# Forming the gates of seven pairs of endings together in a three-product graph kernel

## The chip, the cores and the metric

The kernel runs on one core of one Trainium2 chip. The metric is the device time of one execution in microseconds. The chip's engines are named as in the profile: PE is TensorE's matmul, PEld its weight load, DVE is VectorE, ACT is ScalarE, SP is the engine that issues the transfers.

## The reference

A two-layer graph network over 8192 nodes with 64 channels each. The adjacency matrix `adj` (8192 x 8192, 32-bit floats) is multiplied three times with a matrix of 64 columns, and each product needs the result of the one before.

```
h = max(layernorm(x), 0)
x = x + (adj @ h) @ weight                     # first product
h = max(layernorm(x), 0)
h = relu(ggc(h, adj, W1, wih1, ...))           # second product
x = x + relu(ggc(h, adj, W2, wih2, ...))       # third product

def ggc(x, adj, W, wih, whh, bih, bhh):
    m = adj @ (x @ W)
    gi, gh = m @ wih.T + bih, x @ whh.T + bhh  # each split into r, z, n
    r, z = sigmoid(i_r + h_r), sigmoid(i_z + h_z)
    n = tanh(i_n + r * h_n)
    return (1 - z) * n + z * x
```

## The kernel before

`adj` is cut into 16 x 16 blocks of 512 x 512 (1 MB each). PE multiplies a block with the 64 columns of one product (a single use: four matmuls of 128 x 64 weights and 512 columns, two of which run side by side in the two column halves of the array) or of two products at once (a double use). A 32-bit matmul is two instructions in the trace. SP brings the blocks into 13 slots, in the order in which they are used first. The results of a row of blocks are summed in one of four PSUM banks (`acc`). When PE turns to another row, the group of uses is closed and DVE adds the bank to the row's sums in `part` (`flush`, lines 596 and 605).

When the last block of a row of the second or third product is done, the row has an ending, numbered e in order of time: 0 to 15 are those of the second product, 16 to 31 those of rows 0 to 15 of the third. An ending of the third product runs through these steps:

- `flush` on DVE, which ends the row's sum (`g_sum`).
- `gates` on PE: the reset gate's matmuls (line 826) and the update gate's (line 828), each 128 x 64 weights on 256 columns for both sides of the output, then the two parts of the new state (line 832) as four matmuls in tiles of 64 x 64. They write the PSUM tensor `ps`: bank 0 holds reset and update, bank 1 the state's part, bank 2 the sum's part. PE waits for the ending before it: `g_arg` (its argument has been read) and `g_z` (its update gate has been read).
- `reset` on ACT (line 473) into the single buffer `r`; it waits for the argument of the ending before. `update` on ACT (lines 480, 481): z and 1 - z.
- `argument` on DVE (lines 686, 689) from both parts of the new state and r; `tanh` on ACT (line 485).
- `keep` on DVE (line 703): z times the old state. `state` on DVE (lines 709, 714, 722): the new state, added to x. SP then stores the row, in the order of the endings.

The order of all steps on PE, DVE and ACT is written by a planner (`Plan`) when the kernel is built. It walks through the uses with its own units for each step, and each engine executes its list in that order. The units that matter at the end of the kernel are these:

```
US = {"double": 3.46, "single": 1.74, ... "gates": 1.55,
      "back": 0.45, "flush": 0.75, ... "reset": 0.5, "argument": 0.95,
      "update": 0.95, "keep": 0.95, "tanh": 0.5, "state": 0.95, ... "hop": 0.2, ...
```

A step on PE comes before the next use if it is due, that is if its inputs are there by the planner's clock (`due`). The gates also need `gates_free`: the ending before has its argument and update gate behind it. A flush of an ending takes two of its units. The list of uses ends with `[("A3", i, k) for i in range(NB) for k in (1, 0) if k <= i]`: for each row of the third product the blocks of columns 1 and 0. So all sixteen endings of the third product lie in the last 80 us, one for every two single uses. In the order that this gives, two endings' gates come with one use between them, then three uses follow: gates 18, use, gates 19, three uses, gates 20, and so on. Behind the last use come gates 30 and gates 31.

Of the kernel before, what the change touches and what calls it, by code (L numbers as in the profile page):

```python
# [10 lines left out]
B = 512  # L11
# [6 lines left out]
HOLDS = 5  # L18
SUMS = 3
SQUARE = 32  # L20


BACKS = 4
# [10 lines left out]
class Plan:  # L34
# [8 lines left out]
    def __init__(self):  # L43
        self.order = {"pe": [], "dve": [], "act": []}
        self.uses, self.loads, self.groups, self.gates = [], [], [], []
        self.free = {"pe": US["begin"], "dve": 0.0, "act": 0.0}
        self.bank_free = [0.0] * BANKS
        self.slot_free = [0.0] * SLOTS
        self.slot_loads = [0] * SLOTS
        self.slot_last = [None] * SLOTS  # L50
        self.dma = US["inputs"]
        self.gates_free = 0.0
        self.issued = self.stated = 0
        self.known = {2: {}, 3: {}}
        self.held = {}
        self.joins = {}
        self.left = Counter({(p, r): NB for p in (1, 2, 3) for r in range(NB)})
        self.coming, self.steps, self.number = [], [], 0
        self.run()
# [36 lines left out]
    def do_step(self, at, stage, arg):  # L96
        self.order["pe"].append((stage, arg))
        self.free["pe"] = at + US[stage]
        after = self.free["pe"] + US["hop"]
        if stage == "project":  # L100
            def known(at):
                self.known[2][arg] = at
                self.later(at + US["rest"] * (arg == NB - 1), "dve", "lay", arg, US["lay"],
                           lambda at: self.later(at, "act", "laid", arg, US["laid"]))

            def h(at):
                self.later(at, "dve", "h", arg, US["h"], known)

            self.later(after, "dve", "norm", arg, US["norm"], lambda at: self.later(at, "act", "root", arg, US["root"], h))
        elif stage == "back":  # L110
            self.later(after, "act", "y3", arg, US["y3"], lambda at: self.opened(arg, at))
        else:
            self.issued += 1
            product, row = self.gates[arg]

            def state(at):
                self.stated += 1
                if product == 2:
                    self.later(at, "act", "halves", arg, US["halves"])
                    if sum(p == 2 for p, _ in self.gates[:arg]) < BACKS:  # L120
                        self.step(at, "back", arg)
                    else:
                        self.gates_free = at
                        self.later(at, "dve", "unturn", arg, US["unturn"], lambda at: self.later(
                            at, "act", "spread", arg, US["spread"], lambda at: self.opened(arg, at, free=False)))

            def update(at):
                done.append(at)
                self.gates_free = max(done) if product == 3 and len(done) == 2 else NEVER
                self.later(at, "dve", "keep", arg, US["keep"])  # L130

            def tanh(at):
                done.append(at)
                self.gates_free = max(done) if product == 3 and len(done) == 2 else NEVER
                self.later(at, "act", "tanh", arg, US["tanh"],
                           lambda at: self.later(at, "dve", "state", arg, US["state"] + 0.45 * (product == 3), state))

            done = []
            self.gates_free = NEVER
            self.later(after - 0.3, "act", "update", arg, US["update"], update)  # L140
            self.later(after - 0.5, "act", "reset", arg, US["reset"],
                       lambda at: self.later(at, "dve", "argument", arg, US["argument"], tanh))
# [70 lines left out]
    def run(self):  # L213
        todo = []
        for r in range(NB):
            column = [("D1", i, r - 1) for i in range(r + 1, NB) if r]
            todo += column * (r <= 2) + [("A1", r, k) for k in range(NB - 1, r - 1, -1)] + [("D1", r, r - 1)] * (r > 0)
            todo += [("B", r, r)] + column * (r > 2)
        for r in range(NB - 1, -1, -1):
            todo += [("D3", r, k) for k in range(NB - 1, r, -1)]  # L220
            todo += [("A3", i, r + 1 + (r < 2)) for i in range(r + 1 + (r < 2), NB) if r != 1]
        todo += [("A3", i, k) for i in range(NB) for k in (1, 0) if k <= i]

        def due():
            found = [x for x in self.steps if x[0] <= self.free["pe"] and (x[2] != "gates" or self.gates_free <= self.free["pe"])]
            return min(found) if found else None

        while todo or self.coming or self.steps:
            now = self.free["pe"]
            self.advance(now)  # L230
            if step := due():
                self.steps.remove(step)
                self.do_step(now, *step[2:])
                continue
            if use := next((x for x in todo if self.ready(*x) <= now), None):
                todo.remove(use)
                self.use(*use, hold=use[0] == "A1" and use[1] == use[2])
                continue
            early = next((x for x in todo if x[0] == "D3" and self.ready("B", *x[1:]) <= now), None)
            if early:  # L240
                _, row, k = early
                todo.remove(early)
                todo.insert(next(n for n, x in enumerate(todo) if x[0] == "A3" and x[2] == k), ("A3", row, k))
                self.use("B", row, k, hold=len(self.held) < HOLDS)
                continue
            self.close()
            waits = [x[0] for x in self.steps] + [at for of in self.known.values() for at in of.values()]
            waits += [self.gates_free] + [x[0] for x in self.coming[:1]]
            self.free["pe"] = min((x for x in waits if now < x < NEVER), default=now)


def build(nc, blocks, x, consts_in_, staged_in, out):
# [16 lines left out]
    with ctx:  # L269
# [50 lines left out]
        ps_x = ps[:, 3, :B // 2]  # L320
        ps_f = ps[:, 0, :]
        SIDES = (slice(0, C), slice(C, P))
        SQUARES = [slice(i, i + SQUARE) for i in range(0, P, SQUARE)]

        def piece(ap, s):
# [2 lines left out]
        def packed(ap):  # L328
            return ap.rearrange("p (c n) -> p c n", n=P)
# [98 lines left out]
        def _(act):  # L428
# [40 lines left out]
            def reset(e):  # L469
                act.wait_ge(g_reset, e + 1)  # L470
                if e:
                    act.wait_ge(g_arg, e)
                nc.scalar.activation(r[:, :], ps_r, ACT.Sigmoid, bias=bias[:, GATES[e][0] - 2, 0:1]).then_inc(g_r, 1)  # L473

            def update(e):
                layer = GATES[e][0] - 2
                act.wait_ge(g_reset, e + 1)
                if e >= 2:
                    act.wait_ge(g_state, e - 1)
                nc.scalar.activation(z[e % 2][:, :], ps_z, ACT.Sigmoid, bias=bias[:, layer, 1:2])  # L480
                nc.scalar.activation(z_off[e % 2][:, :], ps_z, ACT.Sigmoid, bias=bias[:, layer, 2:3], scale=-1.0).then_inc(g_z, 1)  # L481

# [47 lines left out]
        def _(dve):  # L530
# [149 lines left out]
            def argument(e):  # L680
                bias_nh = bias[:, GATES[e][0] - 2, 4:5]
                dve.wait_ge(g_r, e + 1)
                dve.wait_ge(g_new, e + 1)
                if e >= 2:
                    dve.wait_ge(g_state, e - 1)
                nc.vector.scalar_tensor_tensor(out=n[e % 2][:, :], in0=ps_nh, scalar=bias_nh, in1=r[:, :],  # L686
                                               op0=ALU.add, op1=ALU.mult).then_inc(g_step, 1)
                dve.wait_ge(g_step, STEPS_TO["argument", e])
                nc.vector.tensor_tensor(n[e % 2][:, :], n[e % 2][:, :], ps_ni, ALU.add).then_inc(g_arg, 1)  # L689

            def keep(e):
                product, row = GATES[e]
# [58 lines left out]
        def _(pe):  # L751
# [59 lines left out]
            def gates(e):  # L811
# [7 lines left out]
                pe.wait_ge(g_sum, e + 1)  # L819
                if e == 0:  # L820
                    pe.wait_ge(weights_ready, 1)
                if e:
                    pe.wait_ge(g_arg, e)
                    pe.wait_ge(g_z, e)
                for s, side in enumerate(SIDES):
                    nc.tensor.matmul(packed(ps_r[side, :]), w[:, :C], piece(sums, s), start=True, stop=True)  # L826
                for s, side in enumerate(SIDES):
                    last = nc.tensor.matmul(packed(ps_z[side, :]), w[:, C:2 * C], piece(sums, s), start=True, stop=True)  # L828
                last.then_inc(g_reset, 1)
                for s, side in enumerate(SIDES):  # L830
                    for of, to in ((of_state, ps_nh), (of_sum, ps_ni)):
                        last = nc.tensor.matmul(packed(to[side, :]), w[of, 2 * C:], piece(sums[of, :], s), start=True, stop=True)  # L832
                last.then_inc(g_new, 1)

            def back(e):
                pe.wait_ge(g_state, e + 1)
# [62 lines left out]
```

## Time and profile before

| | |
|---|---|
| median of 3 runs | 1415.44 us (1415.3 to 1416.05) |
| the profiled execution | 1414.99 us |
| its span, first to last instruction | 1413.2 us |
| granted TensorE clock, mean | 1.000 |
| PE busy | 1385.4 us (98%) |
| DVE busy | 547.5 us (39%) |
| ACT busy | 229.1 us (16%) |
| transfers | 557.45 MB, mean 394 GB/s |

The span is what the trace covers; 1.8 us of the execution lie around it. The shares are averages over the whole kernel; a stage is read from the table by stage and the timeline.

### The profile page before, as it was taken

The numbers are of one execution on the slowest core, as the hardware profiler recorded it, in microseconds if no ns is written. First come the engines' busy times: TensorE is split into PE (matmuls) and PEld (weight loads), VectorE is DVE, ScalarE is ACT, GpSimd is POOL, SyncE is SP. The second block draws the span as 40 slices with busy tenths as digits, with TensorE's granted clock in tenths as the row PEclk, the third lists the DMA queues.
The fourth block names the chain that finished last, engine by engine and source line by source line (L and its number), as shares of the span: only waits on it lengthen the run. The fifth ranks groups of instructions, "written<-read, shape, count | busy, mean of one in ns | idle before, by whom it ended". The sixth has DMA issues, their size and how long they took to land.

```text
span 1413.2 us, 16886 instructions
## 1 busy us (share of the span) xinstructions
PE 1385.4 (98%) x6796; PEld 470.7 (33%) x6796; DVE 547.5 (39%) x986; ACT 229.1 (16%) x767; POOL 0.2 (0%) x4
## 2 busy tenths in 40 slices
PE   5899999999999999999999999999999999999998
PEld 1233333333333333333333333333333333333332
DVE  6222214221313322334578763431522506011888
ACT  1100101010101101112153342211201101020233
POOL 0000000000000000000000000000000000000000
PEclk9999999999999999999999999999999999999999
DMA  9999999999999999999899999999999999988994
GB/s 388 422 420 421 422 420 421 420 422 422 420 409 384 414 386 358 381 384 359 313 379 420 421 420 422 420 421 422 421 422 421 389 419 368 420 299 311 415 421 162
DMA packets 78989, 557.45 MB, mean 394 GB/s; under 512 B 8768, under 2 KB 10944, under 8 KB 11456
## 3 DMA queue, kind: packets, MB, share of 16 engines
q1 hardware_dynamic: 78912, 556.38, 97.0%
q8 instruction: 54, 0.88, 0.3%
q14 instruction: 23, 0.19, 0.0%
HBM read 554.24 MB, written 2.10 MB: 394 GB/s over the span
## 4 chain that ended last, share of the span: by engine, by line
PE 95%; DMA 4%; DVE 0%; SPq 0%; issue 0%; DVEq 0%
PE acc L792 54%; PE acc L797 38%; DMA raw<-in_blocks 4%; PE ps L832 1%; PE ps L826 1%; PE ps L828 1%; PE ps L807 0%; SPq L419 0%; DVE zh L703 0%; SPq L410 0%; PE ps L840 0%; DVE n L686 0%; DVE h_new L714 0%; DVE n L709 0%; DVE part L605 0%
## 5 line engine op out<-in xcount | busy, mean ns | idle before, releaser
L792 PE MATMUL acc<-raw,y 128*64 128x512 f32 x3536 | 767.2, 592 | 0.0
L797 PE MATMUL acc<-raw,y 128*64 128x512 f32 x2608 | 579.7, 596 | 20.8 <-DMA raw<-in_blocks 20.7
L792 PEld LDWEIGHTS acc<-raw,y 128*64 128x64 f32 x3536 | 253.5, 137 | 498.6 <-issue 498.3
L797 PEld LDWEIGHTS acc<-raw,y 128*64 128x64 f32 x2608 | 183.5, 137 | 389.1 <-issue 354.5
L596 DVE TENSOR_TENSOR part<-acc,part 64x512 f32<-64x512 f32 x192 | 131.6, 685 | 228.7 <-PE acc L797 207.3
L614 DVE TENSOR_TENSOR part<-acc,part 128x512 f32<-128x512 f32 x93 | 64.2, 692 | 174.3 <-PE acc L792 174.1
L605 DVE TENSOR_TENSOR part<-acc,part 64x512 f32<-64x512 f32 x184 | 127.3, 692 | 6.4
L597 DVE COPY part<-acc 64x512 f32<-64x512 f32 x19 | 13.0, 684 | 301.0 <-PE acc L792 296.7
L446 ACT ACTIVATE st<-st 128x4 f32<-128x4 f32 x16 | 3.3, 205 | 590.3 <-DVE st L652 590.3
L473 ACT ACTIVATE r<-ps,bias 128x256 f32<-128x256 f32 x32 | 15.1, 473 | 396.1 <-PE ps L828 396.1
L466 ACT COPY x1w<-sq 32x64 f32<-32x64 f32 x256 | 62.0, 242 | 39.0 <-DVE sq L664 36.2
L500 ACT ACTIVATE y<-sq 32x64 f32<-32x64 f32 x192 | 48.7, 254 | 28.5 <-DVE sq L678 26.3
L456 ACT COPY mt<-yt 32x128 f32<-32x128 f32 x128 | 37.9, 296 | 44.5 <-DVE yt L671 43.1
L590 DVE TENSOR_TENSOR agg<-acc,part 64x256 f32<-64x256 f32 x30 | 12.5, 417 | 30.5 <-PE acc L792 30.3
L612 DVE COPY part<-acc 128x512 f32<-128x512 f32 x14 | 9.7, 692 | 37.7 <-PE acc L792 37.7
L643 DVE TENSOR_TENSOR x1w<-x1w,ps 128x256 f32<-128x256 f32 x16 | 6.7, 421 | 34.3 <-PE ps L807 34.3
L506 ACT ACTIVATE part<-h_new 64x256 f32<-64x256 f32 x32 | 13.2, 414 | 38.1 <-DVE h_new L714 37.9
L686 DVE SCALAR_TENSOR_TENSOR n<-ps,bias,r 128x256 f32<-128x256 f32 x32 | 15.5, 484 | 9.4 <-PE ps L832 5.5
L485 ACT ACTIVATE n<-n,bias 128x256 f32<-128x256 f32 x32 | 16.3, 508 | 14.6 <-DVE n L689 14.6
L481 ACT ACTIVATE z_off<-ps,bias 128x256 f32<-128x256 f32 x32 | 15.2, 474 | 0.0
L480 ACT ACTIVATE z<-ps,bias 128x256 f32<-128x256 f32 x32 | 14.9, 466 | 0.0
L714 DVE TENSOR_TENSOR h_new<-n,zh 128x256 f32<-128x256 f32 x32 | 13.6, 425 | 1.1
(63 smaller groups left out, 276.9 us busy)
## 6 DMA issues: line engine op xcount, KB each, us to landing
raw<-in_blocks SPq DMA_DIRECT2D x526, 1024.0 KB, 14.5
out_x<-x1w SPq DMA_DIRECT2D x16, 128.0 KB, 6.1
x1w<-in_x SPq DMA_DIRECT2D x1, 1024.0 KB, 7.5
x1w<-in_x SPq DMA_DIRECT2D x1, 512.0 KB, 5.5
x1w<-in_x SPq DMA_DIRECT2D x1, 384.0 KB, 3.3
mt<-in_staged SPq DMA_DIRECT2D x1, 262.0 KB, 10.2
consts<-in_consts SPq DMA_DIRECT2D x1, 256.0 KB, 12.6
x1w<-in_x SPq DMA_DIRECT2D x1, 192.0 KB, 2.4
```

What stands on the lines that cost most here:

```text
L456: last = nc.scalar.copy(to[SQUARES[h], :, at], of[at, :, h, :])
L466: last = nc.scalar.copy(to[SQUARES[2 * s + h], :, at], of[at, s, h, :, :])
L473: nc.scalar.activation(r[:, :], ps_r, ACT.Sigmoid, bias=bias[:, GATES[e][0] - 2, 0:1]).then_inc(g_r, 1)
L481: nc.scalar.activation(z_off[e % 2][:, :], ps_z, ACT.Sigmoid, bias=bias[:, layer, 2:3], scale=-1.0).then_inc(g_z, 1)
L485: nc.scalar.activation(n[e % 2][:, :], n[e % 2][:, :], ACT.Tanh, bias=bias[:, GATES[e][0] - 2, 3:4])\
L500: last = nc.scalar.activation(to[at, s, h, :, :], of[SQUARES[2 * s + h], q, :, :], ACT.Relu)
L596: return nc.vector.tensor_tensor(target(product, side), bank[side, :], part[side, row, :], ALU.add)
L605: return nc.vector.tensor_tensor(dst, bank[other, :], dst, ALU.add)
L614: last = nc.vector.tensor_tensor(part[:, row, :], bank, part[:, row, :], ALU.add)
L686: nc.vector.scalar_tensor_tensor(out=n[e % 2][:, :], in0=ps_nh, scalar=bias_nh, in1=r[:, :], op0=ALU.add, op1=ALU.mult).then_inc(g_step, 1)
L792: last = nc.tensor.matmul(bank[side, :], (y13, y2)[half][:, u["k"], kt, :], moving, start=opens and kt == 0, stop=closes and kt == KT - 1)
L797: last = nc.tensor.matmul(bank[side, :], (y13, y2)[half][:, u["k"], kt, :], moving, start=opens and kt < 2, stop=closes and kt >= KT - 2)
```

## The change

The endings 16 to 29 become seven pairs (16 and 17, ... 28 and 29); 30 and 31 stay alone. The planner starts the gates of the first of a pair only when those of the second are due too, and sets both one behind the other. On PE the reset and update gates of the first come first, then those of the second, then the four 64 x 64 matmuls of the first and the four of the second. The second's reset and update gates go to bank 3, its new state's parts to the second halves of banks 1 and 2 (`gate_banks`). The second has no wait for the first one's argument and update; `g_new` is raised by two behind both new states. `under_way` counts the endings of the third product whose gates are being read; the next gates are free when it is zero.

```diff
--- before.py
+++ after.py
@@ -20,6 +20,9 @@
 SQUARE = 32
 
 
+PAIRED = tuple(range(NB, 2 * NB - 2, 2))
+
+
 BACKS = 4
 WEIGHTS_LOAD, WEIGHTS_ROW = 150, 8
 FIRST = ((15, 16), (12, 15), (8, 12), (0, 8))
@@ -50,6 +53,7 @@
         self.slot_last = [None] * SLOTS
         self.dma = US["inputs"]
         self.gates_free = 0.0
+        self.under_way = 0
         self.issued = self.stated = 0
         self.known = {2: {}, 3: {}}
         self.held = {}
@@ -126,17 +130,23 @@
 
             def update(at):
                 done.append(at)
-                self.gates_free = max(done) if product == 3 and len(done) == 2 else NEVER
+                if product == 3 and len(done) == 2:
+                    self.under_way -= 1
+                    self.gates_free = NEVER if self.under_way else at
                 self.later(at, "dve", "keep", arg, US["keep"])
 
             def tanh(at):
                 done.append(at)
-                self.gates_free = max(done) if product == 3 and len(done) == 2 else NEVER
+                if product == 3 and len(done) == 2:
+                    self.under_way -= 1
+                    self.gates_free = NEVER if self.under_way else at
                 self.later(at, "act", "tanh", arg, US["tanh"],
                            lambda at: self.later(at, "dve", "state", arg, US["state"] + 0.45 * (product == 3), state))
 
             done = []
             self.gates_free = NEVER
+            self.under_way += product == 3
+            after += 1.3 * (arg in PAIRED)
             self.later(after - 0.3, "act", "update", arg, US["update"], update)
             self.later(after - 0.5, "act", "reset", arg, US["reset"],
                        lambda at: self.later(at, "dve", "argument", arg, US["argument"], tanh))
@@ -223,6 +233,8 @@
 
         def due():
             found = [x for x in self.steps if x[0] <= self.free["pe"] and (x[2] != "gates" or self.gates_free <= self.free["pe"])]
+            found = [x for x in found if x[2] != "gates" or x[3] not in PAIRED or any(
+                y[0] <= self.free["pe"] and y[2:] == ("gates", x[3] + 1) for y in self.steps)]
             return min(found) if found else None
 
         while todo or self.coming or self.steps:
@@ -231,6 +243,10 @@
             if step := due():
                 self.steps.remove(step)
                 self.do_step(now, *step[2:])
+                if step[2] == "gates" and step[3] in PAIRED:
+                    partner = next(x for x in self.steps if x[2:] == ("gates", step[3] + 1))
+                    self.steps.remove(partner)
+                    self.do_step(self.free["pe"], *partner[2:])
                 continue
             if use := next((x for x in todo if self.ready(*x) <= now), None):
                 todo.remove(use)
@@ -320,6 +336,13 @@
         ps_x = ps[:, 3, :B // 2]
         ps_f = ps[:, 0, :]
         SIDES = (slice(0, C), slice(C, P))
+
+        def gate_banks(e):
+
+            if e - 1 not in PAIRED:
+                return ps_r, ps_z, ps_nh, ps_ni
+            return ps[:, 3, :B // 2], ps[:, 3, B // 2:], ps[:, 1, B // 2:], ps[:, 2, B // 2:]
+
         SQUARES = [slice(i, i + SQUARE) for i in range(0, P, SQUARE)]
 
         def piece(ap, s):
@@ -470,13 +493,14 @@
                 act.wait_ge(g_reset, e + 1)
                 if e:
                     act.wait_ge(g_arg, e)
-                nc.scalar.activation(r[:, :], ps_r, ACT.Sigmoid, bias=bias[:, GATES[e][0] - 2, 0:1]).then_inc(g_r, 1)
+                nc.scalar.activation(r[:, :], gate_banks(e)[0], ACT.Sigmoid, bias=bias[:, GATES[e][0] - 2, 0:1]).then_inc(g_r, 1)
 
             def update(e):
                 layer = GATES[e][0] - 2
                 act.wait_ge(g_reset, e + 1)
                 if e >= 2:
                     act.wait_ge(g_state, e - 1)
+                ps_z = gate_banks(e)[1]
                 nc.scalar.activation(z[e % 2][:, :], ps_z, ACT.Sigmoid, bias=bias[:, layer, 1:2])
                 nc.scalar.activation(z_off[e % 2][:, :], ps_z, ACT.Sigmoid, bias=bias[:, layer, 2:3], scale=-1.0).then_inc(g_z, 1)
 
@@ -683,10 +707,10 @@
                 dve.wait_ge(g_new, e + 1)
                 if e >= 2:
                     dve.wait_ge(g_state, e - 1)
-                nc.vector.scalar_tensor_tensor(out=n[e % 2][:, :], in0=ps_nh, scalar=bias_nh, in1=r[:, :],
+                nc.vector.scalar_tensor_tensor(out=n[e % 2][:, :], in0=gate_banks(e)[2], scalar=bias_nh, in1=r[:, :],
                                                op0=ALU.add, op1=ALU.mult).then_inc(g_step, 1)
                 dve.wait_ge(g_step, STEPS_TO["argument", e])
-                nc.vector.tensor_tensor(n[e % 2][:, :], n[e % 2][:, :], ps_ni, ALU.add).then_inc(g_arg, 1)
+                nc.vector.tensor_tensor(n[e % 2][:, :], n[e % 2][:, :], gate_banks(e)[3], ALU.add).then_inc(g_arg, 1)
 
             def keep(e):
                 product, row = GATES[e]
@@ -819,18 +843,29 @@
                 pe.wait_ge(g_sum, e + 1)
                 if e == 0:
                     pe.wait_ge(weights_ready, 1)
-                if e:
-                    pe.wait_ge(g_arg, e)
-                    pe.wait_ge(g_z, e)
+                if e - 1 not in PAIRED:
+                    if e:
+                        pe.wait_ge(g_arg, e)
+                        pe.wait_ge(g_z, e)
+                ps_r, ps_z, ps_nh, ps_ni = gate_banks(e)
                 for s, side in enumerate(SIDES):
                     nc.tensor.matmul(packed(ps_r[side, :]), w[:, :C], piece(sums, s), start=True, stop=True)
                 for s, side in enumerate(SIDES):
                     last = nc.tensor.matmul(packed(ps_z[side, :]), w[:, C:2 * C], piece(sums, s), start=True, stop=True)
                 last.then_inc(g_reset, 1)
-                for s, side in enumerate(SIDES):
-                    for of, to in ((of_state, ps_nh), (of_sum, ps_ni)):
-                        last = nc.tensor.matmul(packed(to[side, :]), w[of, 2 * C:], piece(sums[of, :], s), start=True, stop=True)
-                last.then_inc(g_new, 1)
+
+                def new(ps_nh, ps_ni, sums):
+                    for s, side in enumerate(SIDES):
+                        for of, to in ((of_state, ps_nh), (of_sum, ps_ni)):
+                            last = nc.tensor.matmul(packed(to[side, :]), w[of, 2 * C:], piece(sums[of, :], s), start=True, stop=True)
+                    return last
+
+                if e - 1 in PAIRED:
+
+                    new(*gate_banks(e - 1)[2:], part[:, GATES[e - 1][1], :])
+                    new(ps_nh, ps_ni, sums).then_inc(g_new, 2)
+                elif e not in PAIRED:
+                    new(ps_nh, ps_ni, sums).then_inc(g_new, 1)
 
             def back(e):
                 pe.wait_ge(g_state, e + 1)
```

## Rows read from the trace of the kernel before

**Rows 1.** The page's first part: busy us (share of the span) and instructions per engine.
```profile
PE 1385.4 (98%) x6796; PEld 470.7 (33%) x6796; DVE 547.5 (39%) x986; ACT 229.1 (16%) x767; POOL 0.2 (0%) x4
```

**Rows 2.** Table by stage, periods of four uses: us, PE, PEld, DVE, ACT, POOL busy, clock, DMA share, GB/s.
```profile
1332.50:1342.58 10.08, 10.08 (x68) 3.71 (x66) 8.80 (x18) 3.42 (x8) 0.00 (x0) 1.00 1.01 419
...
1392.98:1403.06 10.08, 10.08 (x68) 3.71 (x66) 8.80 (x18) 3.42 (x8) 0.00 (x0) 1.00 0.08 27
```

**Rows 3.** The chain that ended last, in order of time: start, us, what.
```profile
698.33 10.30 PE acc L797 x48
...
1332.53 0.43 PE ps L826 x4
...
1333.40 0.59 PE ps L832 x8
1333.99 1.87 PE acc L797 x8
...
1397.79 5.33 PE acc L797 x24
```

**Rows 4.** Timeline of DVE in one period: start, us, line, operation, tiles [idle before, releaser].
```profile
1342.66 0.68 DVE L596 TENSOR_TENSOR part<-acc,part 64x512 f32<-64x512 f32 x1 [0.47 <-PE acc L797]
...
1344.31 0.48 DVE L686 SCALAR_TENSOR_TENSOR n<-ps,bias,r 128x256 f32<-128x256 f32 x1 [0.24 <-PE ps L832]
...
1345.29 0.86 DVE L703 TENSOR_TENSOR zh<-z,part 64x256 f32<-64x256 f32 x2
1346.17 0.43 DVE L709 TENSOR_TENSOR n<-n,z_off 128x256 f32<-128x256 f32 x1
...
1347.52 0.48 DVE L686 SCALAR_TENSOR_TENSOR n<-ps,bias,r 128x256 f32<-128x256 f32 x1
...
1349.37 0.68 DVE L596 TENSOR_TENSOR part<-acc,part 64x512 f32<-64x512 f32 x1
...
1350.93 0.42 DVE L709 TENSOR_TENSOR n<-n,z_off 128x256 f32<-128x256 f32 x1
```

**Rows 5.** Timeline of the weight loads around one ending's gates.
```profile
1342.44 0.14 PEld L826 LDWEIGHTS ps<-part,consts 128*64 128x64 f32 x2 [0.29 <-issue]
1342.66 0.36 PEld L828 LDWEIGHTS ps<-part,consts 128*64 128x64 f32 x4
1343.40 0.21 PEld L832 LDWEIGHTS ps<-part,consts 64*64 64x64 f32 x8 [0.39 <-issue]
```

**Rows 6.** Timeline of ACT behind the same ending: reset gate, second update gate.
```profile
1343.52 0.47 ACT L473 ACTIVATE r<-ps,bias 128x256 f32<-128x256 f32 x1 [4.60 <-PE ps L828]
...
1344.25 0.47 ACT L481 ACTIVATE z_off<-ps,bias 128x256 f32<-128x256 f32 x1
```

**Rows 7.** Timeline of all engines behind the last single use.
```profile
1405.31 0.42 DVE L689 TENSOR_TENSOR n<-n,ps 128x256 f32<-128x256 f32 x1
...
1406.03 0.65 PE L826 MATMUL ps<-part,consts 128*64 128x256 f32 x4 [1.48 <-DVE n L689]
...
1407.04 0.66 PE L832 MATMUL ps<-part,consts 64*64 64x256 f32 x8
...
1407.91 0.48 DVE L686 SCALAR_TENSOR_TENSOR n<-ps,bias,r 128x256 f32<-128x256 f32 x1
...
1410.68 0.42 DVE L722 SCALAR_TENSOR_TENSOR x1w<-h_new,x1w 128x256 f32<-128x256 f32 x1
```

**Rows 8.** Table by stage of the last 1.7 us, columns as in rows 2.
```profile
1411.50:1412.00 0.50, 0.00 (x0) 0.00 (x0) 0.00 (x0) 0.00 (x0) 0.00 (x0) 1.00 0.04 14
1412.00:1412.50 0.50, 0.00 (x0) 0.00 (x0) 0.00 (x0) 0.00 (x0) 0.00 (x0) 0.90 0.74 248
1412.50:1413.20 0.70, 0.00 (x0) 0.00 (x0) 0.00 (x0) 0.00 (x0) 0.00 (x0) 0.50 0.00 0
```

**Rows 9.** The single uses' line until 30 us: duration ns min/median/max, first and last start.
```profile
L797 PE MATMUL acc<-raw,y x60: 592/592/1112, 12.2 to 30.0; 128*64 128x512 f32 x60
```


## The prediction

> **What bounds the kernel now.** The page's first part [rows 1] has TensorE (PE) busy for 98% of the span and VectorE (DVE) for 39%. That average hides the stretch that the change touches. All sixteen endings of the third product lie behind 1332.5 us, and the table by stage [rows 2] shows what that stretch is: each period of 10.08 us (four single uses, two endings; seven of them, the first and the last are shown) has PE busy throughout and VectorE busy for 8.80 us. The reader is to see that here two engines are nearly full. The transfers are not a third. Their share is 1.01 in the first of these periods and 0.08 in the last, so every block has landed by about 1393, while uses go on to 1403; a PE that is 2 us earlier finds its blocks there.
>
> The chain of waits [rows 3] gives PE's prices. Six single uses in a row took 10.30, so 1.717 each. An ending's reset and update gates cost 0.43 each (four instructions). The new state's 64x64 part took 0.59 where its columns need 0.43, as the other shapes show: 0.16 for the change of shape. The single use behind it took 1.87: 0.15 for the change back.
>
> The timeline of VectorE [rows 4] gives its prices from start to start, since the gaps between its instructions count. An argument takes 0.97 (1344.31 to 1345.29), a keep 0.88, a state 1.35. An ending's flush takes 1.65 when an argument follows, 1.56 when a state follows. Two endings sum to 9.61 of the 10.08: the only slack is the 0.47 that the first row waits for PE. VectorE runs at 95% there, not at the 87% of its busy time.
>
> **The change, part by part.** *Removed on PE:* for each pair one change to 64x64 and one back, 0.16 + 0.15 = 0.32. A pair costs 10.08 - 4 x 1.717 - 0.32 = 2.90 instead of 3.21. Seven pairs are 2.2 us, and PE's last use would end at 1400.9 instead of 1403.1. No instruction is removed. The second run of 64x64 tiles has no row: it costs 0.43 if its weights are loaded under the run ahead of it, 0.59 if not. I take 0.43, because the update gates follow the reset gates, same rows of the array, at 0.43, with the loads of the ones done while the others run [rows 5]. The other end is kept for the range.
>
> The Trainium skill ("TensorE: Matmul & The Clock Gate", What overlaps and what doesn't) says that weight loads overlap matmuls in flight only when the row group differs. By that sentence the second run pays 0.16, and the sum below gains 1.0 us; the rows on the 128x64 shape are against it, none shows the 64x64 shape.
>
> *Moved:* the planner now lets an ending with an even number start only when its partner's flush is done. Its units say that a flush lands 1.9 behind the close of a group, and a single use is 1.74, so two uses must pass. Worked through, the pairs 16, 20, 24 and 28 start when the group of ending e+2 closes, 18, 22 and 26 one use later. These units set the order alone; no time below comes from them. Ending 16 had its gates at once, at 1332.53; now they start two uses later, at 1335.96, and VectorE loses that time. From there pairs follow at 2.90 + 5 x 1.717 = 11.485 and 2.90 + 3 x 1.717 = 8.05 in turn, so pair 28 starts at 1335.96 + 3 x 19.535 = 1394.57.
>
> *The later new states:* the argument of e now waits until both new states are formed: 4 x 0.43 + 0.59 + 0.43 = 2.74 behind the pair's start, and 0.21 more from PE's end to VectorE's start (1407.70 to 1407.91 [rows 7]), 2.95. For an ending alone the same sum is 2 x 0.43 + 0.59 + 0.21 = 1.66. Queued behind it on VectorE are both keeps, both states and the flushes in the planner's order. The partner's reset on ScalarE waits for this argument, since r has one buffer, and has behind it update and tanh; a reset and two updates take 1.20 [rows 6], so the partner's r is there 0.5 behind the argument, under the keep of 0.88, and nothing is late. The other banks for the partner's gates cost nothing: same instruction, same size.
>
> *VectorE step by step,* from a pair's start, with A, K, S, F for argument, keep, state, flush (F ahead of a keep has no row; I take 1.60 between 1.56 and 1.65):
> First pair: A 2.95, K, A, K, S, F, S, F, free at 12.56. The next argument is possible at 11.485 + 2.95 = 14.44: 1.9 us lost.
> Pair 18: A 2.95, K, A, F, K, S, S, F, free at 12.60, that is 4.55 behind the start of pair 20 (8.05 later). So pair 20 begins its argument at 4.55 and not at 2.95, and is done at 14.16, 0.3 ahead of the next. Pairs 22 to 26 repeat this.
> Pair 28: A 4.55, K 5.52, A 6.40, K 7.37, S 8.25, F of ending 31 9.60, S 11.16. Ending 30: A 12.51, K 13.48, S 14.36. Ending 31: A 15.71, K 16.68, S 17.56, end 18.91.
> PE's last uses end at 2.90 + 3.43 = 6.33, so VectorE has 12.6 us of work left there, where it had 8.0 before (1403.12 to 1411.10 [rows 3, 7]).
>
> *Sum:* the last state ends at 1394.57 + 18.91 = 1413.48 instead of 1411.10, **2.4 us later**; the store behind it is the same. The profiled execution was 1414.99 at a span of 1413.2 and becomes 1417.4. The median of the runs is 0.45 above it: 1415.44 + 2.4 = 1417.8. That is 0.17%; 0.2% (2.83 us) is about what a measurement of this kernel can tell from no change. In short, PE's saving arrives, and a late start of the vector chain with a longer tail takes it and as much again.
>
> Read by stage [rows 2, 4], a gain on PE meets a VectorE with 0.47 us to spare per period, and a pair wants 0.32 of it; counting PE's saving alone the kernel would take 1413.2, counting VectorE's end 1417.8. The Trainium skill ("TensorEngine Tiling (Array Packing)", PSUM Bottleneck) speaks for the second: tiling speeds up TensorE and not the evacuation of its results, which may then become the limit.
>
> **Rivals.**
> *The clock falls ahead of the last ending (slower).* PE forms ending 30 until 9.1 behind pair 28's start (its wait for the second argument ends at 7.4, 0.30 to start, 1.45 of work). Ending 31 waits for the argument of 30, at 13.45 + 0.30. PE is idle for 4.6 us. In the trace the clock was still full until 1412.0 and fell in the half microsecond behind (0.90 on average, so at about 1412.4), 4.7 us after the last matmul's end at 1407.70 [rows 7, 8]. At the lower level, 1.2 GHz (a matmul of 512 columns took up to 1112 ns at the start of the kernel against 592 [rows 9]), the 1.28 us of columns of ending 31 double; its argument starts at 16.9 instead of 15.7. Total +3.6 us, 1419.0. It decides from 0.4 us of delay on. For it: PE idles here nearly as long as it had when the clock fell in the trace. Against: that fall is the only one that can be read, and it came later.
> *The second run loads in the open (slower).* Then 0.16 less is saved in each of the six pairs ahead of pair 28, which starts 1.0 us later, and so does all behind it: +3.4 us, 1418.8. It decides from 0.07 us per pair. For it: the eight loads of the 64x64 run come in one block at its start [rows 5]. Against: the first run pays for these because the shape changes. This is what the sentence of the Trainium skill's page ("TensorE: Matmul & The Clock Gate", What overlaps and what doesn't) would bring.
> *The gain lands.* If VectorE could make up its late start, the end would move with PE: 1415.44 - 2.2 = 1413.2. Against: it has 9.61 of work for periods of 9.77.
> *The pairs form elsewhere.* If the last pair starts one use later, 1396.29, its chain runs A 2.95, K, A, F, K, S, S to 10.95 and ends at 17.35: +2.5 us, so nothing hangs on it. Worse only if PE itself has to wait for a late flush of the partner: some +4 us.
>
> **How the numbers follow.** My sum 0.60, of which one fifth reaches over 0.2%, because its own uncertainty is some 0.5 us (thirty gaps of a few hundredths, the 1.60, the 0.21). Clock 0.20, open loads 0.10, PE waiting 0.04: all slower. The gain 0.06, half of it over 0.2%. So slower 0.12 + 0.20 + 0.10 + 0.04 = 0.46, faster 0.03, same 0.51. The range reaches from the lower end of my own sum with some of the gain's side, 1416.4, to over the two slower rivals, 1419.6. Within my own sum alone it would be 1417.2 to 1418.5.
>
> **What would show it.** Right: PE's first pair starts at 1336; a use behind each pair of 1.87 and only one per pair; the second 64x64 run adds 0.43; PE's last single use ends near 1401; arguments of the even endings start 2.95 or 4.55 behind the pair; VectorE is idle for 1.9 us ahead of ending 18 and hardly again; the last state ends near 1413.5. Wrong: a pair over 3.0 us on PE; the last ending's gates at the half clock; VectorE waiting in every pair, or PE waiting for a flush ahead of 1401.

## The result and the profile after

The changed kernel takes 1418.88 us (median of 11 runs, 1418.3 to 1419.79), the kernel before 1415.65 us (11 runs). The ratio is 1.0025, 95% interval 1.0017 to 1.0032: 3.2 us slower by the medians. With seven changes of shape fewer on PE the kernel is slower by a quarter of a per cent.

The span went from 1413.2 to 1417.9. One part of this is not the change: in the changed kernel's profiled execution the first matmul starts at 13.09 and not at 12.19, and the end of row 1's sum, which the change does not touch, lies 1.4 us later. To leave that out, runs are compared below by a **stretch**: from VectorE's flush of row 1's group to the end of the last state. It is 1332.58 to 1411.10 before, 78.52 us, and 1333.96 to 1415.39 + 0.42 after, 81.85 us: 3.33 us longer. (The expectations count from the close of that group, which is 0.05 us earlier, and give 78.6 and 81.9.) VectorE's timeline has the flush before and with the change, and the chain of waits of the changed kernel has the last state's end:

```profile
1332.58 0.68 DVE L596 TENSOR_TENSOR part<-acc,part 64x512 f32<-64x512 f32 x1 [2.02 <-PE acc L797]
...
1333.96 0.68 DVE L620 TENSOR_TENSOR part<-acc,part 64x512 f32<-64x512 f32 x1 [2.02 <-PE acc L821]
...
1415.39 0.42 DVE x1w L746
```

The chain of waits of the changed kernel (start, us, what), around the first three pairs:

```profile
1337.35 0.43 PE ps L852 x4
...
1339.07 1.02 PE ps L860 x16
1340.10 8.73 PE acc L821 x40
1348.83 0.43 PE ps L852 x4
...
1351.58 5.30 PE acc L821 x24
1356.88 0.43 PE ps L852 x4
```

This answers to [rows 3]. Both new states' parts take 1.02 together: the 0.59 of [rows 3] for the first, so 0.43 for the second. Five uses behind a pair take 8.73, that is 5 x 1.717 and one change back of 0.15. From pair to pair it is 11.48 and 8.05, as worked out. PE's part came out to about a hundredth, and its last use ends 2.2 us earlier in the stretch.

The timeline of VectorE in the changed kernel, the rows behind a wait for PE from the first argument on, and one argument without one:

```profile
1340.22 0.48 DVE L710 SCALAR_TENSOR_TENSOR n<-ps,bias,r 128x256 f32<-128x256 f32 x1 [1.42 <-PE ps L860]
...
1351.72 0.48 DVE L710 SCALAR_TENSOR_TENSOR n<-ps,bias,r 128x256 f32<-128x256 f32 x1 [2.18 <-PE ps L860]
...
1361.26 0.48 DVE L710 SCALAR_TENSOR_TENSOR n<-ps,bias,r 128x256 f32<-128x256 f32 x1 [0.25 <-DVE part L629]
...
1371.25 0.48 DVE L710 SCALAR_TENSOR_TENSOR n<-ps,bias,r 128x256 f32<-128x256 f32 x1 [0.68 <-PE ps L860]
...
1390.79 0.48 DVE L710 SCALAR_TENSOR_TENSOR n<-ps,bias,r 128x256 f32<-128x256 f32 x1 [0.68 <-PE ps L860]
...
1412.61 0.48 DVE L710 SCALAR_TENSOR_TENSOR n<-ps,bias,r 128x256 f32<-128x256 f32 x1 [1.16 <-PE ps L860]
```

The kernel before waited seven times 0.47, of which [rows 4] has one. Now VectorE waits ahead of the first arguments of pairs: 1.42 at pair 16 (behind 2.02 ahead of a flush), 2.18 at pair 18, 0.68 at 22 and 26; pair 20 (and 24, 28) finds it late and waits for nothing but its own flush. The last wait, 1.16 ahead of ending 31, has another cause, which the end of the timeline and the table by stage (clock in the third column from the end) show:

```profile
1403.42 0.65 PE L852 MATMUL ps<-part,consts 128*64 128x256 f32 x4 [1.13 <-DVE n L713]
...
1409.44 1.12 PE L852 MATMUL ps<-part,consts 128*64 128x256 f32 x4 [4.34 <-DVE n L713]
...
1411.35 1.13 PE L860 MATMUL ps<-part,consts 64*64 64x256 f32 x8
```

```profile
1405.10:1407.00 1.90, 0.00 (x0) 0.00 (x0) 1.72 (x4) 0.84 (x2) 0.00 (x0) 1.00 0.20 69
1407.00:1408.00 1.00, 0.00 (x0) 0.00 (x0) 0.93 (x3) 0.00 (x0) 0.00 (x0) 0.85 0.00 0
1408.00:1408.50 0.50, 0.00 (x0) 0.00 (x0) 0.47 (x2) 0.00 (x0) 0.00 (x0) 0.50 0.00 0
...
1409.44:1412.50 3.06, 3.04 (x16) 1.13 (x16) 1.90 (x5) 1.33 (x4) 0.00 (x0) 0.50 0.08 26
```

PE idles for 4.34 us ahead of ending 31. Its clock is full until 1407, falls within the next microsecond (0.85 on average), and all gates of ending 31 run at 0.50, the 1.2 GHz level: 1.12 where [rows 7] have 0.65.

### The profile page after: what moved, and what is told of

Same layout as the page of the kernel before. It is cut to its first block, busy times and chain, and to the rows that moved or that the text cites. A ratio compares the mean times of both kernels' runs of the same rounds, so it can differ in the third digit from the quotient of the medians.

```text
span 1417.9 us, 16879 instructions
## 1 busy us (share of the span) xinstructions
PE 1385.2 (98%) x6796; PEld 472.6 (33%) x6796; DVE 546.7 (39%) x986; ACT 228.8 (16%) x767; POOL 0.2 (0%) x4
## 4 chain that ended last, share of the span: by engine, by line
PE 94%; DMA 4%; DVE 1%; SPq 0%; issue 0%; DVEq 0%
PE acc L816 54%; PE acc L821 37%; DMA raw<-in_blocks 4%; PE ps L860 1%; PE ps L852 1%; PE ps L854 1%; PE ps L831 0%; SPq L442 0%; DVE zh L727 0%; DVE n L710 0%; DVE h_new L738 0%; DVE part L629 0%; DVE n L733 0%; DVE part L620 0%; SPq L433 0%
## 5 line engine op out<-in xcount | busy, mean ns | idle before, releaser
L852 PE MATMUL ps<-part,consts 128*64 128x256 f32 x64 | 10.2, 397 | 5.5 <-DVE n L713 5.5
```

## The experiments

All runs, with the stretch of the profiled execution (the flush's start, the last state's end) and the ratio of the times to the kernel before on the same chip. The medians are of 11 executions, of 5 for after_split, 10 for after_last and 9 for after_six:

| run | flush starts, last state ends | stretch | median, us | ratio, 95% interval |
|---|---|---|---|---|
| before | 1332.58, 1411.10 | 78.52 | 1415.65 | |
| changed | 1333.96, 1415.81 | 81.85 | 1418.88 | 1.0025 (1.0017 to 1.0032) |
| after_warm | 1333.42, 1414.56 | 81.14 | 1418.1 | 1.0017 (1.0008 to 1.0026) |
| after_warm2 | 1333.35, 1413.96 | 80.61 | 1417.77 | 1.0015 (1.0006 to 1.0024) |
| after_split | 1333.30, 1417.02 | 83.72 | 1420.92 | 1.0035 (1.0023 to 1.0048) |
| after_one | 1333.04, 1411.27 | 78.23 | 1415.36 | 0.9997 (0.9988 to 1.0006) |
| after_last | 1333.56, 1415.76 | 82.20 | 1419.38 | 1.0027 (1.0017 to 1.0036) |
| after_six | 1332.95, 1416.04 | 83.09 | 1419.39 | 1.0026 (1.0016 to 1.0035) |
| before_late | 1333.41, 1411.95 | 78.54 | 1415.84 | 1.0002 (0.9993 to 1.0011) |
| before_nokeep | 1333.63, 1411.70 | 78.07 | 1415.27 | 0.9996 (0.9987 to 1.0005) |
| after_nokeep | 1333.74, 1412.99 | 79.25 | 1415.89 | 1.0002 (0.9993 to 1.001) |
| before_half | 1332.33, 1410.53 | 78.20 | 1415.68 | 1.0001 (0.9992 to 1.001) |
| after_half | 1333.34, 1413.98 | 80.64 | 1417.72 | 1.0014 (1.0005 to 1.0023) |
| after_one_half | 1333.27, 1411.18 | 77.91 | 1415.31 | 0.9995 (0.9986 to 1.0004) |

**Theory A:** the stretch ends when VectorE ends; what it idles among the pairs is lost unless later periods have room to give it back, and the fallen clock comes on top. **Rivals:** B, the clock is the whole loss; C, each pair costs its share; D, the last pair alone is the loss.

### The clock: work for PE in its last gap

The changed kernel, with matmuls between the gates of 30 and 31 that write a bank nobody reads any more (one single use; in the second run the loop over `kt` goes round twice):

```diff
+            def warm():
+                g = len(GROUPS) - BANKS
+                pe.wait_ge(flushed, g + 1)
+                for kt in range(KT):
+                    side = SIDES[kt % 2]
+                    nc.tensor.matmul(acc[side, g % BANKS, :], y13[:, 0, kt, :], raw[:, LOADS[-1]["slot"], kt, :],
+                                     start=True, stop=True)
...
                 elif stage == "gates":
+                    if arg == 2 * NB - 1:
+                        warm()
                     gates(arg)
```

> PE works through one extra single use (four matmuls into a bank that nobody reads any more) between the gates of 30 and of 31. The stretch counted from the close of row 1's group to the end of the last state was 78.6 us before and 81.9 us with the change. Theory A (VectorE's idle time sets the end, and the fallen clock adds about 0.9 us to it): the last gates run at the full clock, 81.0 us, a run of about 1418.0. Rival B (the fallen clock is the whole loss, VectorE would have caught up): 76.4 us, about 1413.4. If the clock costs nothing: 81.9 us.

In the profiled execution one use did not keep the clock. PE idled for 2.50 us behind it, and the clock fell while the gates of 31 were already running. (Four of this run's eleven executions have a mean granted clock of 1.000, which suggests that it stayed up in them.) The table by stage of that run, the idle time, the first gates, and the two stretches behind:

```profile
1406.36:1408.88 2.52, 0.03 (x2) 0.03 (x1) 2.35 (x6) 0.22 (x1) 0.00 (x0) 1.00 0.13 46
1408.88:1409.30 0.42, 0.41 (x4) 0.37 (x6) 0.41 (x2) 0.29 (x1) 0.00 (x0) 1.00 0.11 34
1409.30:1409.70 0.40, 0.40 (x7) 0.17 (x2) 0.37 (x2) 0.00 (x0) 0.00 (x0) 0.93 0.07 20
1409.70:1411.23 1.53, 1.52 (x12) 0.31 (x8) 1.12 (x3) 1.03 (x3) 0.00 (x0) 0.50 0.00 0
```

> As the run with one extra single use, but with two, so that PE idles only about a microsecond ahead of ending 31's gates. There the clock still fell while these gates ran and the stretch was 81.2 us. Theory A: at the full clock from start to end VectorE does not wait for ending 31, 80.9 to 81.0 us, 0.9 us under the changed kernel, and still 2.4 us over the kernel before. Rival (the clock is more than that): under 80.5 us.

With two, the timeline's last gates run at the full clock, and the argument of 31 starts without a wait:

```profile
1408.84 0.65 PE L852 MATMUL ps<-part,consts 128*64 128x256 f32 x4 [0.79 <-DVE n L713]
...
1409.85 0.66 PE L860 MATMUL ps<-part,consts 64*64 64x256 f32 x8
...
1410.76 0.48 DVE L710 SCALAR_TENSOR_TENSOR n<-ps,bias,r 128x256 f32<-128x256 f32 x1
```

The stretch is 80.61: the clock costs 81.85 - 80.61 = 1.24 us, and 2.1 us of the loss stay without it. Rival B, which wanted 76.4, falls.

### What the merged run itself is worth

The same pairs and order, but each ending's 64x64 matmuls directly behind its own update gate; `g_new` is still raised for both at the end:

```diff
-                if e - 1 in PAIRED:
-
-                    new(*gate_banks(e - 1)[2:], part[:, GATES[e - 1][1], :])
-                    new(ps_nh, ps_ni, sums).then_inc(g_new, 2)
-                elif e not in PAIRED:
-                    new(ps_nh, ps_ni, sums).then_inc(g_new, 1)
+                last = new(ps_nh, ps_ni, sums)
+                if e not in PAIRED:
+                    last.then_inc(g_new, 2 if e - 1 in PAIRED else 1)
```

> The same pairs in the same order, but each ending's 64x64 matmuls follow its own update gate, so that nothing is saved on PE; the arguments still wait for both. Theory A: PE's last use ends 2.2 us later than with the change, VectorE gets more idle time, 83.8 us, +1.9 us on the changed kernel. If the saving on PE is worthless behind VectorE: 81.9 us, no difference.

The chain of waits of this run shows the first pair with its second change of shape (0.58 for the partner's reset gate, 0.59 for each new state):

```profile
1337.55 0.59 PE ps L860 x8
1338.14 0.58 PE ps L852 x4
1338.72 0.43 PE ps L854 x4
1339.15 0.59 PE ps L860 x8
```

The stretch is 83.72, 1.87 longer than with the merged run, as expected. So PE's saving arrives in full: merging is worth 1.9 us inside this order, and the order without it costs 5.2.

### Which pairs cost: the first, the last, the first six

Only `PAIRED` differs: `(NB,)`, `(2 * NB - 4,)` and `tuple(range(NB, 2 * NB - 4, 2))`.

> Only 16 and 17 are a pair, all others alone. Theory A: ending 16 starts two uses later, but VectorE takes that back out of the 0.47 us that it waits in each later period: 78.7 us, the time of the kernel before (+0.0 to +0.1). Rival C (each pair costs its share, because its first argument waits for both new states): a seventh of 3.3 us, 79.1 us.

> Only 28 and 29 are a pair, all others alone. Theory A: VectorE runs dry ahead of this pair, nothing behind it gives the time back, and the clock falls too: 82.1 us, +3.5 us on the kernel before, as much as all seven pairs. Rival C: 79.1 us, +0.5 us.

With the first pair alone the stretch is 78.23, 0.3 under the kernel before; with the last pair alone 82.20, 3.7 over it, more than with all seven. (Some 1.2 of that is the clock, an estimate from the last wait below; no run of this order keeps the clock.) Rival C falls twice. The timeline of VectorE with the last pair alone shows where it runs dry: ahead of a flush and of the argument of 28, and at the end for the half clock:

```profile
1397.47 0.68 DVE L620 TENSOR_TENSOR part<-acc,part 64x512 f32<-64x512 f32 x1 [2.02 <-PE acc L821]
1400.30 0.48 DVE L710 SCALAR_TENSOR_TENSOR n<-ps,bias,r 128x256 f32<-128x256 f32 x1 [1.42 <-PE ps L860]
1412.56 0.48 DVE L710 SCALAR_TENSOR_TENSOR n<-ps,bias,r 128x256 f32<-128x256 f32 x1 [1.17 <-PE ps L860]
```

The same 1.42 stands at the first pair, where it is given back: with only 16 and 17 paired, VectorE then waits for PE at no row for more than 0.3 us until the end. Is it then the last pair alone (rival D)?

> Six pairs, 16 to 27; the endings 28 to 31 alone, as before the change. Theory A (what VectorE idles among the pairs is lost wherever it is, since no later period has room to give it back, and the end of the kernel has no pair to blame): 81.0 us from the close of row 1's group to the end of the last state, as the changed kernel at the full clock, 2.4 us over the kernel before. Rival D (the last pair alone is the loss, as in the run in which only 28 and 29 are a pair): 78.6 us or less, and with PE's saving of six pairs down to 77.

It is not. The stretch is 83.09, although no pair stands at its end. That is 2.1 more than theory A expected, and the timeline says why: now the gates of both last endings run at the half clock, and VectorE waits 1.16 for each.

```profile
1405.31 1.12 PE L852 MATMUL ps<-part,consts 128*64 128x256 f32 x4 [3.87 <-DVE n L713]
...
1408.48 0.48 DVE L710 SCALAR_TENSOR_TENSOR n<-ps,bias,r 128x256 f32<-128x256 f32 x1 [1.16 <-PE ps L860]
...
1412.84 0.48 DVE L710 SCALAR_TENSOR_TENSOR n<-ps,bias,r 128x256 f32<-128x256 f32 x1 [1.16 <-PE ps L860]
```

Less these two waits it would be 80.8, an estimate, beside the 80.61 of all seven pairs at the full clock.

### The late start by itself

The kernel before, in whose planner the gates of 16 wait until row 2 is closed:

```diff
         def due():
...
+            found = [x for x in found if x[2:] != ("gates", NB) or not self.left[3, 2]]
```

> The kernel before with one change in its order: the gates of ending 16 wait for two more single uses, all endings alone. This is the late start by itself. Theory A: VectorE loses 3 us at the start and gets them back by not waiting for PE in the later periods, 78.7 us, no difference from the kernel before. If a late start is lost for good: 81 to 82 us.

The stretch is 78.54 against 78.52. VectorE waits for a second closing group, 2.02 us, ahead of its first argument. Behind that it waits for a closing group only once, for 0.22, until its timeline has the 0.47 of the kernel before again, from 1383.81 on:

```profile
1336.85 0.68 DVE L597 TENSOR_TENSOR part<-acc,part 64x512 f32<-64x512 f32 x1 [2.02 <-PE acc L798]
...
1383.81 0.68 DVE L597 TENSOR_TENSOR part<-acc,part 64x512 f32<-64x512 f32 x1 [0.47 <-PE acc L798]
```

A late start costs nothing where each later period has 0.47 us to spare.

### VectorE relieved

In two runs the keeps of the third product are left out (`keep` returns at once for it; the new states use an old product and wait for the update gate themselves), in the kernel before and in the changed one.

> The kernel before with the sixteen keeps of the third product left out (z times the old state, 0.88 us of VectorE each; the new states then use an old product). VectorE has room: the last state ends 78.2 us behind the close of row 1's group instead of 78.6, since what remains behind the last use is a chain through ScalarE and PE.

> The changed kernel with the same sixteen keeps left out. Theory A (the loss is VectorE's): it nearly vanishes, 78.2 us, 0.1 us over the kernel before without its keeps, or up to 1.2 us over it if the clock falls in the 3 us in which PE waits ahead of ending 31. If the loss comes from something else than VectorE's load (the pairs' order on PE, the banks): 81.5 us, still 3.3 us over.

Stretches of 78.07 and 79.25. The difference of the two orders falls from 3.33 to 1.18. The rest is about the clock's price, though no run shows this pair at the full clock: the changed kernel's last gates run at half speed again, and VectorE waits for them:

```profile
1407.00 1.09 PE L856 MATMUL ps<-part,consts 128*64 128x256 f32 x4 [3.48 <-DVE n L713]
...
1410.14 0.48 DVE L710 SCALAR_TENSOR_TENSOR n<-ps,bias,r 128x256 f32<-128x256 f32 x1 [1.47 <-PE ps L864]
```

In three more, GpSimd does the second half of each keep, and the state waits for it ahead of `h_new`; VectorE then also waits for its own half:

```diff
-                for s, side in enumerate(SIDES):
+                for s, side in enumerate(SIDES[:1] if product == 3 else SIDES):
                     last = nc.vector.tensor_tensor(packed(zh[e % 2][side, :]), ...)
                 last.then_inc(g_step, 1)
+                if product == 3:
+                    dve.wait_ge(g_step, STEPS_TO["keep", e])
...
+                if product == 3:
+                    dve.wait_ge(g_keep, e - NB + 1)
...
+        @block.gpsimd
+        def _(pool):
+            for e in range(NB, 2 * NB):
+                row = GATES[e][1]
+                pool.wait_ge(g_z, e + 1)
+                pool.wait_ge(g_halves, HALVES[row])
+                pool.wait_ge(g_state, e - 1)
+                nc.gpsimd.tensor_tensor(packed(zh[e % 2][C:, :]), packed(z[e % 2][C:, :]),
+                                        piece(part[C:, row, :], 1), ALU.mult).then_inc(g_keep, 1)
```

> The kernel before with the second half of each keep of the third product on GpSimd, which has nothing else to do there. VectorE is relieved by 0.4 us per ending: 78.2 us, 0.4 us under the kernel before, about 1415.2. If GpSimd's work slows VectorE's or is late for the state: 78.6 us or more.

> The changed kernel with the second half of each keep of the third product on GpSimd; in the kernel before this relieved VectorE by about 0.25 us per ending. Theory A: the changed kernel gains more from it than the kernel before (0.3 us), since VectorE is its limit: 80.7 us with the fallen clock, 1.2 us under the changed kernel. If VectorE is not the limit there: 81.6 us.

> A candidate: only the pair 16 and 17, whose shape changes are saved and whose late start VectorE takes back, and the half keeps on GpSimd. 77.9 us, 0.7 us under the kernel before, about 1415.0; it can't be told from that by its time alone.

Stretches of 78.20, 80.64 and 77.91. The groups by line of the kernel before with this edit show its price: 728 ns on GpSimd, and VectorE's own half slower beside it, on average 589 ns instead of 422.

```profile
L762 POOL TENSOR_TENSOR zh<-z,part 64x256 f32<-64x256 f32 x16 | 11.6, 728 | 1396.8 <-ACT z_off L482 1396.8
...
L704 DVE TENSOR_TENSOR zh<-z,part 64x256 f32<-64x256 f32 x16 | 9.4, 589 | 0.5
```

The same relief takes 0.3 us from the kernel before and 1.2 from the changed one. The candidate, one early pair and the half keeps, is 0.6 us under the kernel before in its stretch; its time, 0.9995 (0.9986 to 1.0004), cannot be told from it.

The traces also show where the loss arises. PE does not wait for VectorE until its last use, and the last pair whose argument waits for PE is 26. The chains of waits of the kernel before and of the changed one, at the gates of 26, and behind them the changed kernel's chain going over from PE to VectorE:

```profile
1382.93 0.43 PE ps L826 x4
...
1387.90 0.43 PE ps L852 x4
...
1389.63 1.07 PE ps L860 x16
...
1390.79 0.50 DVE n L710
```

VectorE's timeline has the argument of 26 in the kernel before, in after_warm2, in after_nokeep and in after_half:

```profile
1384.63 0.48 DVE L686 SCALAR_TENSOR_TENSOR n<-ps,bias,r 128x256 f32<-128x256 f32 x1 [0.24 <-PE ps L832]
...
1390.18 0.48 DVE L710 SCALAR_TENSOR_TENSOR n<-ps,bias,r 128x256 f32<-128x256 f32 x1 [0.68 <-PE ps L860]
...
1390.57 0.48 DVE L710 SCALAR_TENSOR_TENSOR n<-ps,bias,r 128x256 f32<-128x256 f32 x1 [2.90 <-PE ps L864]
...
1390.16 0.48 DVE L711 SCALAR_TENSOR_TENSOR n<-ps,bias,r 128x256 f32<-128x256 f32 x1 [1.71 <-PE ps L875]
```

From the start of its stretch this argument starts at 52.05 in the kernel before and at 56.82 or 56.83 in the changed kernel and in these three runs, however much VectorE has to do; in after_split it is 58.69, later by the whole 1.86 that PE does not save there. Of the 4.78 between 52.05 and 56.83, 3.59 lie in PE's start of the gates (three single uses later, less the saving of five pairs) and 1.19 in the wait for both new states. Behind the argument of 26 VectorE goes on without a wait for PE at the full clock and takes 23.78 (after_warm2), where the kernel before takes 26.47: one flush less, and no waits of 0.47. So 4.78 are lost, 2.69 come back, and 2.1 stay. Theory A holds for what lies behind the argument of 26. VectorE's waits ahead of 16, 18 and 22 are not lost as such: by 26 it has caught up with PE and waits again.

## Why the prediction was right, and where it was not

*The time.* 1417.8 was predicted, in a range of 1416.4 to 1419.6; 1418.88 was measured. The sum had +2.4, the likeliest case, and +3.6 if the clock falls; the second is what happened, at +3.33 in the stretch. The rival with a chance of 0.20 came true together with the forecast's own mechanism, so "slower by over 0.2%" (0.46) was the case and not "same" (0.51), by the median; the interval begins at 0.17%. At the full clock the median is 1417.77 (after_warm2), the number of the likeliest case. That it fits so closely is in part luck: the shift is 0.3 smaller than forecast, and the kernel before takes 0.2 more over eleven executions than over the three that the sum began from.

*PE's saving of 0.32 per pair* came out as worked out, and the second run of 64x64 tiles cost 0.43. The sentence of the Trainium skill ("TensorE: Matmul & The Clock Gate", What overlaps and what doesn't), that weight loads overlap only when the row group differs, would have made it 0.59; the chain of waits has 1.02 for both, and the measurement decides.

*The order* was as worked out: starts of pairs 11.48 and 8.05 apart, arguments at 2.87 (1340.22 - 1337.35) and 4.38 (1361.26 - 1356.88) behind the pair, where 2.95 and 4.55 stood.

*VectorE's end.* The step "the last state ends 2.4 us later" measured 2.1 (80.61 - 78.52) at the full clock. Two terms were sized a little too large: the 2.95 above, and a state followed by a flush, which takes 1.26 (1343.94 to 1345.20) and not 1.35, since the flush overlaps its last instruction:

```profile
1343.94 0.43 DVE L733 TENSOR_TENSOR n<-n,z_off 128x256 f32<-128x256 f32 x1
...
1344.86 0.42 DVE L746 SCALAR_TENSOR_TENSOR x1w<-h_new,x1w 128x256 f32<-128x256 f32 x1
1345.20 0.68 DVE L620 TENSOR_TENSOR part<-acc,part 64x512 f32<-64x512 f32 x1
```

So VectorE also stands idle more often than "hardly again" behind 18: 0.68 ahead of 22 and of 26. The rule of the Trainium skill ("TensorEngine Tiling (Array Packing)", PSUM Bottleneck), that tiling speeds up TensorE and not the reading of its results from PSUM, which may become the limit, fits this trace in part: VectorE sets the end, but only behind the argument of 26, and of its instructions there only the flushes and the arguments read PSUM.

*The cause, as the prediction put it in short,* "a late start of the vector chain with a longer tail takes it and as much again", is half wrong. The late start alone costs 0.0 us (before_late), the first pair alone less than nothing (after_one). In the changed kernel too it is made up: VectorE waits for PE again ahead of 18, 22 and 26. The longer tail is shown: behind PE's last use VectorE works for 12.3 us at the full clock (80.61 less the 68.3 at which that use ends), where 12.6 was forecast and 8.0 stood before. What makes it is that PE comes to pair 26 three uses later than to ending 26 before, and that the argument then waits for both new states. How these two, 3.59 and 1.19, would act one without the other is not tested: no run raises `g_new` behind the first new state, and none starts the pairs earlier. Six pairs lose it as well as seven; one pair at the end loses it alone, because nothing comes behind. The sum was right since it followed both engines step by step (it too had VectorE free 0.3 us ahead of the arguments of 22 and 26), not because of the reason given for it.

*The clock.* The condition of that rival was read from one fall of the clock, 4.7 us after the last matmul. Here it fell 2.6 us after PE had ended the gates of 30 (1405.10 to about 1407.7). The price of 1.2 us was right, 1.24 by the stretches; the one delay on which the chance of 0.20 rested did not carry over. The half clock at the last ending's gates stood among the prediction's own signs of being wrong. The granted clock of the eleven runs, 0.996 to 0.998 where the profiled execution of the kernel before has 1.000, suggests that it fell in all of them; the profiled execution alone shows where.

## What to carry to other kernels

Before taking work from one engine, count the next one's time from start to start in the same stretch, gaps included; VectorE stood at 95% here. Then ask what the edit does to the order and to the waits: PE's saving of 1.9 us arrived, and pairs that stand later in PE's order, with arguments that wait for two results instead of one, cost more. Look for the last place at which the second engine still waits for the first: what was lost ahead of it is made up, and the work behind it sets the end. So the same pair of instructions cost nothing at the front of the stretch and 3.7 us at its end. And where the tail is a chain between two engines, look at how long TensorE stands idle in it: its clock may fall just ahead of the last matmuls.

## What the runs showed of the hardware

- The clock fell after quite different idle times: 4.7 us behind the last matmul in the kernel before, 2.6 us in the changed one, and in after_warm while matmuls were running again, behind 2.5 us of idle time. Where all gates of the last ending ran at 0.50, VectorE waited for them for 1.16 to 1.47 us.
- With a half keep on GpSimd (64 x 256, 728 ns), VectorE's half beside it takes 589 ns on average instead of 422 (before_half).
- A flush behind a state starts 0.08 us before the end of the state's last instruction, whose result it does not need (x1w at 1344.86 for 0.42, the flush at 1345.20). A keep behind an argument, which does not need that result either, starts 0.03 us after its end (1340.74 for 0.42, then 1341.19).
